# Vision-tower attention on one core: 64 tokens an image with the class token worked out once, two images on 128 partitions, scores as 32 x 64 array tiles

## The chip, the cores and the metric

The kernel is one program on one core of one Trainium2 chip. The metric is the time of one execution in microseconds (us); runs of a program of this kind agree within about 0.3%. A core has TensorE (PE; matmuls, its results go to the eight banks of PSUM), VectorE (DVE), ScalarE (ACT), GpSimd (POOL, which reads and writes SBUF only), and SyncE (SP), which here issues the DMA transfers. Each engine runs its own instructions in order; they wait for each other on semaphores. The profile splits TensorE in two: PE is the matmul, PEld the load of the stationary operand ahead of it.

## What is computed

There are 64 images. For each, a state-space tokenizer gives 64 rows of 512 numbers; one class token, the same for every image, is put in front. Then one attention layer (16 heads of 32, causal) and one feed-forward layer with experts follow, each on a layer norm and added to its input:

```python
h = _L0_tok_ref(...)                                   # (64 images, 64 tokens, 512)
h = concatenate([broadcast_to(cls_tok, ...), h], 1)    # (64, 65, 512)
h = h + _L0_attn_ref(_layernorm(h), Wq, bq, Wk, bk, Wv, bv, Wo, bo)
h = h + _L0_ffn_ref(_layernorm(h), ...)

# _L0_attn_ref
Q, K, V = proj(Wq, bq), proj(Wk, bk), proj(Wv, bv)     # (b, 16, s, 32)
scores = einsum('bhqd,bhkd->bhqk', Q, K) / 32 ** 0.5
scores = where(causal, -inf, scores)                   # key after query is masked
attn = softmax(scores)
ctx = einsum('bhqk,bhkd->bhqd', attn, V)
out = einsum('bsd,ed->bse', ctx, Wo) + bo
```

The first query sees only the first key, so the class token's own attention output is its value, projected by Wo. It is the same for all images.

## The kernel before

The program has three phases, one behind the other with a barrier between: `tokenizer_phase`, `attention_phase`, `expert_phase`. Rows pass between them through HBM: `tokens` (64, 65, 512) and `mixed` (64, 65, 512). The change is in the attention phase; the other two only lose or gain the class row in `tokens`.

Weights are kept as two f16 halves (`attn_hi`, `attn_lo`, scaled by 64), and activations too (`b_x_hi`, `b_x_lo`; `c_hi`, `c_lo`), so each f32 product is three f16 matmuls: high by high, low by high, high by low. Scores, turns and contexts are done in f32.

The attention phase takes four images at a time, a quad; there are 16 quads. For a quad the 4 x 65 tokens lie side by side as 260 columns, features on partitions. `run_quads` has quad 0 by itself, then a hardware loop of six turns with two quads each (quads 1 to 12), then quads 13, 14 and 15 by themselves. Work is software-pipelined: while the images of quad q are scored, the projections of quad q+1 and the output of quad q-1 run in between. The units are:

- `xt`: turns of the normed rows to feature-major (L852), 4 units of 4 turns;
- `q`, `k`, `v`: projections (L870), each 4 units of 12 matmuls with 260 moving columns;
- `vt`: turns of the values back to token-major (L876), since contexts need keys on partitions;
- `ct`: turns of the contexts to feature-major (L859); `wo`: the output projection (L870); `ot`: turns of its result to token-major (L882), which VectorE adds to the residual rows (L752).

Between them, for every image b of the quad: four bf16 matmuls write the causal mask (L907), four f32 matmuls add the scores (L910), each with 32 x 4 features on the 128 rows of the array and the keys of four heads as 260 columns. GpSimd makes these columns block-diagonal beforehand (`k_diag`, L681). VectorE takes the maximum (L802) and subtracts it (L804), ScalarE takes exp (L724), VectorE sums (L808), TensorE turns the 16 heads' 65 x 65 probabilities (L917), ScalarE and VectorE copy half each out of PSUM (L727, L810), TensorE multiplies by the values (L928, 16 matmuls of 65 x 65 by 65 x 32), VectorE scales by one over the sum (L827). Layer-norm statistics are VectorE's (L765) and the inverse root GpSimd's (L672).

PSUM: banks 0 to 3 scores and turned probabilities, bank 4 contexts, banks 5 to 7 the units in turn. SP loads the rows of quad q+3 in quad q, stores a quad's output, waits for that store, then loads the next residual into the same buffer, then a sixteenth of the experts' weights, which ScalarE and VectorE split into halves (L732, L819).

## Time and profile before

| | |
|---|---|
| median of 3 runs | 3409.06 us (3404.04 to 3409.73) |
| span of the profiled execution | 3408.7 us |
| tokenizer phase, from the start to the first DMA of attention | 471.9 us |
| attention phase, to the first DMA of the experts' phase | 866.7 us |
| experts' phase | 2070.1 us |
| TensorE busy over the span | 3262.8 us, 96% |
| VectorE, ScalarE, GpSimd busy | 52%, 29%, 6% |
| TensorE's granted clock, mean over the span | 0.974 of full speed |

The profiled execution has no time of its own beside its span; its span of 3408.7 us is 0.4 us under the median, so numbers read from the trace can be set against the median as they are. Busy TensorE in this table means that some matmul is under way; matmuls overlap (a 260-column one shows 278 ns and the next starts 111 ns later), so what a matmul costs is read from start to start, in order of time.

### The profile page before, as it was taken

How to read it: one execution, taken by the hardware profiler on the slowest of the kernel's cores; microseconds unless marked ns; L12 is line 12 of the kernel's file. 1: busy time of each engine (PE TensorE's matmuls, PEld its weight loads, DVE VectorE, ACT ScalarE, POOL GpSimd, SP SyncE). 2: the span in 40 equal slices, each digit the busy share in tenths (PEclk: the TensorE clock that was granted, in tenths of full speed). 3: DMA queues.
4: the chain of work that ended last, by engine and by line, in shares of the span. 5: the costliest groups of instructions: out<-in, count | busy, mean ns of one | idle time of the engine just before them, and what ended most of it. 6: DMA issues, size and time to landing. Idle time of an engine off the chain costs nothing.

```text
span 3408.7 us, 77596 instructions
## 1 busy us (share of the span) xinstructions
PE 3262.8 (96%) x33844; PEld 3071.7 (90%) x33844; DVE 1762.2 (52%) x3413; ACT 973.1 (29%) x1909; POOL 198.7 (6%) x137
## 2 busy tenths in 40 slices
PE   7999979999999996999999999999999999999999
PEld 6889857888888885999999999999999999999999
DVE  5655535676667763744444444444444444444443
ACT  4444422333333331422222222222222222222222
POOL 1101001111111110000000000000000000000000
PEclk9999988999999996999999999999999999999999
DMA  1210120111111112200000000000000000000000
GB/s 52 56 47 23 32 58 14 52 41 37 52 43 35 51 39 57 99 12 17 17 17 7 17 12 17 17 14 9 17 12 17 17 11 13 17 12 17 17 7 11
DMA packets 40379, 94.34 MB, mean 28 GB/s; under 512 B 3660, under 2 KB 4493, under 8 KB 39021
## 3 DMA queue, kind: packets, MB, share of 16 engines
q1 hardware_dynamic: 40045, 89.02, 9.5%
q8 instruction: 316, 5.18, 0.6%
q14 instruction: 18, 0.15, 0.0%
HBM read 63.58 MB, written 25.56 MB: 26 GB/s over the span
## 4 chain that ended last, share of the span: by engine, by line
PE 57%; DVE 1%; issue 1%; ACT 0%; DMA 0%; SPq 0%; POOL 0%; DVEq 0%; POOLq 0%
PE ps_ffn L1381 19%; PE ps_ffn L1382 18%; PE ps_ffn L1383 18%; DVE f_rest_lo L1227 1%; PE ps_ffn L1490 1%; PE ps_ffn L1440 0%; PE ps_ffn L1480 0%; PE ps_ffn L1453 0%; PE ps_ffn L1452 0%; PE ps_ffn L1451 0%; DVE f_y L1314 0%; ACT f_y_hi L1168 0%; DVE f_gate L1307 0%; DMA f_select<-in_select 0%; DVE f_y_lo L1316 0%
## 5 line engine op out<-in xcount | busy, mean ns | idle before, releaser
L1381 PE MATMUL ps_ffn<-f_x_hi,arena 128*128 128x208 f16 x1600 | 405.7, 254 | 35.4 <-issue 34.9
L1382 PE MATMUL ps_ffn<-f_x_lo,arena 128*128 128x208 f16 x1600 | 405.7, 254 | 0.0
L1383 PE MATMUL ps_ffn<-f_x_hi,arena 128*128 128x208 f16 x1600 | 405.6, 254 | 0.0
L1168 ACT ACTIVATE f_y_hi<-f_y 128x416 f16<-128x416 f32 x280 | 153.9, 550 | 670.1 <-DVE f_y L1314 670.1
L1381 PE MATMUL ps_ffn<-f_am_hi,arena 128*128 128x208 f16 x1280 | 323.7, 253 | 0.9 <-DVE f_am_lo L1300 0.9
L1382 PE MATMUL ps_ffn<-f_am_lo,arena 128*128 128x208 f16 x1280 | 323.7, 253 | 0.0
L1383 PE MATMUL ps_ffn<-f_am_hi,arena 128*128 128x208 f16 x1280 | 323.6, 253 | 0.0
L1314 DVE SCALAR_TENSOR_TENSOR f_y<-ps_ffn,f_gate 128x416 f32<-128x416 f32 x280 | 165.7, 592 | 301.1 <-PE ps_ffn L1383 238.6
L1307 DVE TENSOR_TENSOR f_gate<-f_gate,f_weight 128x416 f32<-128x416 f32 x280 | 165.0, 589 | 256.9 <-ACT f_gate L1165 253.8
L1381 PE MATMUL ps_ffn<-f_sum_hi,f_rest_hi 128*128 128x208 f16 x1120 | 283.1, 253 | 0.0
L1383 PE MATMUL ps_ffn<-f_sum_hi,f_rest_lo 128*128 128x208 f16 x1120 | 282.9, 253 | 0.0
L1382 PE MATMUL ps_ffn<-f_sum_lo,f_rest_hi 128*128 128x208 f16 x1120 | 282.8, 253 | 0.0
L1316 DVE TENSOR_TENSOR f_y_lo<-f_y,f_y_hi 128x416 f16<-128x416 f32 x280 | 166.0, 593 | 172.4 <-ACT f_y_hi L1168 172.4
L1381 PE MATMUL ps_ffn<-f_x_hi,f_rest_hi 128*128 128x208 f16 x960 | 242.5, 253 | 1.1 <-ACT f_gate L1165 1.1
L1383 PE MATMUL ps_ffn<-f_am_hi,f_rest_lo 128*128 128x208 f16 x960 | 242.5, 253 | 0.0
L1382 PE MATMUL ps_ffn<-f_am_lo,f_rest_hi 128*128 128x208 f16 x960 | 242.5, 253 | 0.0
L1382 PE MATMUL ps_ffn<-f_x_lo,f_rest_hi 128*128 128x208 f16 x960 | 242.5, 253 | 0.0
L1381 PE MATMUL ps_ffn<-f_am_hi,f_rest_hi 128*128 128x208 f16 x960 | 242.5, 253 | 0.0
L1383 PE MATMUL ps_ffn<-f_x_hi,f_rest_lo 128*128 128x208 f16 x960 | 242.5, 253 | 0.0
L1165 ACT ACTIVATE f_gate<-ps_ffn 128x416 f32<-128x416 f32 x280 | 143.2, 511 | 324.9 <-PE ps_ffn L1383 322.5
L870 PE MATMUL ps_attn<-b_x_hi,attn_hi 128*128 128x260 f16 x768 | 214.4, 279 | 1.1 <-DVE b_x_lo L745 1.1
L870 PE MATMUL ps_attn<-b_x_hi,attn_lo 128*128 128x260 f16 x768 | 213.0, 277 | 0.0
(231 smaller groups left out, 8181.9 us busy)
## 6 DMA issues: line engine op xcount, KB each, us to landing
f_stage<-in_w_ffn SPq DMA_DIRECT2D x20, 448.0 KB, 4.4
b_rows<-tokens SPq DMA_DIRECT2D x16, 520.0 KB
resid<-tokens SPq DMA_DIRECT2D x16, 520.0 KB
mixed<-resid SPq DMA_DIRECT2D x16, 520.0 KB
f_rows<-mixed SPq DMA_DIRECT2D x20, 416.0 KB
f_resid<-mixed SPq DMA_DIRECT2D x20, 416.0 KB
out<-f_resid SPq DMA_DIRECT2D x20, 416.0 KB
b_stage<-in_w_ffn SPq DMA_DIRECT2D x16, 513.0 KB, 3.8
```

Of the source, the lines that this page charges most:

```text
L870: last = mm(out[:, 0:T], a[:, m, k, j * P:(j + 1) * P], x[:, k], start=k == 0 and i == 0, stop=k == KT - 1 and i == 2)
L1165: cp(gate[:], bank(2 * par), ACT.Silu, scale=W_UNSCALE).then_inc(S["silu"], 1)
L1168: cp(y_hi[:, par, slot], src, ACT.Copy).then_inc(S["yhi"], 1)
L1227: stt(lo, stage[:, c % STAGES, 0:width], W_SCALE, hi, ALU.mult, ALU.subtract).then_inc(S["wlo"], 1)
L1307: tt(gate[:], gate[:], weight[:, slot].unsqueeze(1).broadcast_to([P, 2, T]), ALU.mult).then_inc(S["scaled"], 1)
L1314: stt(dst, bank(2 * par + 1), W_UNSCALE, gate[:], ALU.mult, ALU.mult).then_inc(S["y"], 1)
L1316: tt(y_lo[:, par, slot], dst, y_hi[:, par, slot], ALU.subtract).then_inc(S["ylo"], 1)
L1381: mm(out_ap, hi, x, start=start, stop=False, skip_group_check=skip)
L1382: mm(out_ap, hi, xl, start=False, stop=False, skip_group_check=skip)
L1383: return mm(out_ap, lo, x, start=False, stop=stop, skip_group_check=skip)
L1490: last = nc.tensor.transpose(ps[0:TR, DOWN + u, k * P:(k + 1) * P], o_t[:, k, u * TR:(u + 1) * TR], eye32[:])
```

## The change

Tokens and rows. `tokens` becomes (64, 64, 512), without the class row. Two images of 64 tokens fill 128 partitions; a quad is two such tiles of 128 tokens, 256 columns. The phase begins with one pass over the class token: its normed row, its key, its value, its output row (`cls_token`, `cls_rest`). The row goes to `mixed[:, 0]` by one DMA. From then on each token's key is taken relative to the class token's key (`key_bias` = bias minus `cls_key`) and each value relative to its value (`value_bias`), so that the class key's score is 0 and its value's share is already in `cls_out`, which GpSimd adds to the residual rows ahead (`seed`). In the softmax the maximum is taken with 0, and exp(-max) is put beside the 16 heads and added to their sums.

Matmuls. Keys and queries are projected as before, two 256-column units in one bank. Values and output are projected across: the tokens are the stationary operand and the weights the 512 moving columns, so that the result is token-major. This takes away the turns `vt` and `ot`. Contexts come out feature-major, since `v_diag` (two heads' values on a block diagonal, 64 columns) is stationary and the turned probabilities move; this takes away `ct`. Scores are 32 f32 matmuls a tile, each on 32 rows and 64 columns of the array, one for each head and image; `k_diag` and GpSimd's part in it go. Probabilities are turned two heads at a time, 128 x 128. The probabilities are scaled by one over the sum before they are turned, by GpSimd (`scale`). Output is added to the residual by one VectorE instruction a tile.

The core of the diff, with the order of the quad on TensorE:

```diff
-    QB = 4
-    QUADS = IMAGES // QB
-    T = QB * S
+    QUADS = IMAGES // 4
+    TILES = 2
+    T = TILES * P
...
+                def scale(m, t):
+                    pool.wait_ge(s_recip, m + 1)
+                    nc.gpsimd.tensor_tensor(heads(t), heads(t),
+                                            recip[:, t].unsqueeze(2).broadcast_to([P, HEADS, S]),
+                                            ALU.mult).then_inc(s_scaled, 1)
+
+                def seed(n, t):
+                    pool.wait_ge(s_resid[t], n * 16 + 16)
+                    nc.gpsimd.tensor_tensor(resid[:, t], resid[:, t], cls_out[:], ALU.add).then_inc(s_seeded, 1)
...
+                def quad(q, par, prev, nxt, nxt2):
+                    if prev:
+                        seed(q, 0)
+                    if nxt2:
+                        root(q + 3)
+                    scale(q * TILES + 1, 1)
+                    if prev:
+                        seed(q, 1)
+                    if nxt:
+                        scale(q * TILES + 2, 0)
...
+                def values(n, t, par):
+                    dve.wait_ge(s_vp, count(n, t, TILES))
+                    for i in range(2):
+                        src = work(f"v{t}")[i * S:(i + 1) * S].rearrange("p (h e d) -> p h e d", e=2, d=DK)
+                        add = value_bias[i * S:(i + 1) * S].rearrange("p (h e d) -> p h e d", e=2, d=DK)
+                        for e in range(2):
+                            last = stt(v_diag[e * S:(e + 1) * S, par, t, i, :, e * DK:(e + 1) * DK], src[:, :, e],
+                                       W_UNSCALE, add[:, :, e], ALU.mult, ALU.add)
+                    last.then_inc(s_v, 1)
...
-                        for t in range(KT):
-                            mm(ps[0:S, SCORES + t, 0:G * S], eye_bf[:], causal[:], start=True, stop=False)
-                        pe.wait_ge(s_diag, count(q, b, QB))
-                        for t in range(KT):
-                            last = mm(ps[0:S, SCORES + t, 0:G * S], q_t[:, par, t, b * S:(b + 1) * S],
-                                      k_diag[:, t].rearrange("p g k -> p (g k)"), start=False, stop=True)
+                def score(m, t):
+                    for g in range(G):
+                        mm(ps[:, g, 0:half], eye_bf[:], causal[:], start=True, stop=True)
+                    for k in range(KT):
+                        for i in range(2):
+                            cols = slice(t * P + i * S, t * P + (i + 1) * S)
+                            for g in range(G):
+                                lanes = slice(g * DK, (g + 1) * DK)
+                                last = mm(ps[i * S:(i + 1) * S, g, k * S:(k + 1) * S], q_t[lanes, k, cols],
+                                          k_t[lanes, k, cols], start=False, stop=True, skip_group_check=True)
+                    last.then_inc(s_scores, 1)
...
+                def contexts(m, t, par):
+                    pe.wait_ge(s_pt_act, m + 1)
+                    pe.wait_ge(s_pt_dve, m + 1)
+                    for i in range(2):
+                        for p in range(PAIRS):
+                            b = p % 2 * S
+                            last = mm(ps[b:b + S, CTX, p // 2 * P + i * S:p // 2 * P + (i + 1) * S],
+                                      v_diag[:, par, t, i, p], probs_t[:, p, i * S:(i + 1) * S], start=True, stop=True)
+                    last.then_inc(s_ctx, 1)
...
+                    pe.wait_ge(s_shift, m + 1)
+                    score(m + 1, 1)
+                    if nxt:
+                        pe.wait_ge(s_xlo, count(q + 1, 1, TILES))
+                        pe.wait_ge(s_v, count(q, 1, TILES))
+                        key_unit(0)
+                        if prev:
+                            pe.wait_ge(s_wo, count(q - 1, 0, TILES))
+                        key_unit(1)
+                        query_unit(0)
+                    pe.wait_ge(s_shift, m + 2)
+                    turn_probs(m, 0)
...
+                        out_unit(q - 1, 1)
+                        pe.wait_ge(s_clo, m)
...
+                    contexts(m, 0, par)
...
+                        score(m + 2, 0)
+                        value_unit(0)
+                        value_unit(1)
...
+                        x_turned(q + 2, 0)
+                    if nxt:
+                        pe.wait_ge(s_shift, m + 3)
+                    turn_probs(m + 1, 1)
+                    if nxt2:
+                        pe.wait_ge(s_v, count(q + 1, 0, TILES))
+                        x_turned(q + 2, 1)
+                        pe.wait_ge(s_xlo, count(q + 2, 0, TILES))
+                    else:
+                        pe.wait_ge(s_wo, count(q - 1, 1, TILES))
+                    out_unit(q, 0)
+                    if nxt:
+                        pe.wait_ge(s_v, count(q + 1, 1, TILES))
+                    contexts(m + 1, 1, par)
```

On TensorE, where one image's contexts end and the next image's scores begin, the program before has these rows (L870 projections lie around them, L876 turns values):

```order
L870 MATMUL ps_attn<-c_hi,attn_lo 128x260
L876 MATMUL ps_attn<-b_eye,v_t 65x128 [waits b_vt_copied_D]
L876 MATMUL ps_attn<-b_eye,v_t 65x128 x3
L928 MATMUL ps_attn<-v_rows,probs_t 65x32 [waits b_contexts_normed,b_probs_t_dve,b_probs_t_act]
L928 MATMUL ps_attn<-v_rows,probs_t 65x32 x15
L907 MATMUL ps_attn<-causal,b_eye_bf 65x260 [waits b_probs_t_dve,b_probs_t_act]
L907 MATMUL ps_attn<-causal,b_eye_bf 65x260 x3
L910 MATMUL ps_attn<-k_diag,q_t 65x260 [waits b_key_blocks]
L910 MATMUL ps_attn<-k_diag,q_t 65x260 x3
```

The changed program has these at the same place, once for a tile of two images (L998 contexts, L975 mask, L981 scores, L948 the values' projection):

```order
L998 MATMUL ps_attn<-probs_t,v_diag 64x64 [waits b_probs_t_dve,b_probs_t_act,b_values]
L998 MATMUL ps_attn<-probs_t,v_diag 64x64 x15
L975 MATMUL ps_attn<-causal,b_eye_bf 128x256 [waits b_keys,b_queries,b_shifted]
L975 MATMUL ps_attn<-causal,b_eye_bf 128x256 x3
L981 MATMUL ps_attn<-k_t,q_t 64x64 x32
L948 MATMUL ps_attn<-attn_hi,b_x_hi 128x512
```

Four score matmuls of 260 columns have become 32 of 64 columns, for two images instead of one, and the wait for `k_diag` is gone.

Later in the quad the changed TensorE program has two turns of the normed rows (L932) around the turn of the probabilities (L988), and behind them the output projection with its waits:

```order
L932 MATMUL ps_attn<-b_eye,b_normed 128x128 [waits b_normed]
L932 MATMUL ps_attn<-b_eye,b_normed 128x128 x3
L988 MATMUL ps_attn<-b_eye,probs 128x128 [waits b_probs_scaled,b_shifted]
L988 MATMUL ps_attn<-b_eye,probs 128x128 x7
L932 MATMUL ps_attn<-b_eye,b_normed 128x128 [waits b_normed,b_values]
L932 MATMUL ps_attn<-b_eye,b_normed 128x128 x3
L948 MATMUL ps_attn<-attn_hi,c_hi 128x512 [waits b_context_low,b_x_low]
```

The first output matmul waits for `b_x_low`, the low half of the rows just turned, because both use bank 6.

On VectorE the program before has this for one image (L802, L804 the softmax's first half, L747 copies of turned values, L808 the sums, L810 the copy of turned probabilities):

```order
L802 TENSOR_REDUCE top<-ps_attn 65x16 [waits b_scores]
L804 TENSOR_TENSOR probs<-ps_attn,top 65x1040 [waits b_maxima]
L740 ISA
L747 COPY v_rows<-ps_attn 65x512 [waits b_vt_products]
L740 REGISTER_ALU
L747 COPY v_rows<-ps_attn 65x512 [waits b_vt_products]
L808 TENSOR_REDUCE sums<-probs 65x16 [waits b_exponentials]
L810 COPY probs_t<-ps_attn 65x520 [waits b_probs_turned]
```

In the changed program the same engine has this between a tile's scores and the low half for which TensorE's output projection waits (L820 to L825 the softmax's first half, L812 the values with their bias, L830 to L834 the sums, L804 the low half):

```order
L820 TENSOR_REDUCE top<-ps_attn 128x16 [waits b_scores]
L821 ISA
L822 TENSOR_SCALAR top<-top 128x16 [waits b_maxima]
L823 REGISTER_ALU
L824 TENSOR_SCALAR probs<-top 128x16 [waits b_maxima]
L825 TENSOR_TENSOR probs<-ps_attn,top 128x1024
...
L830 TENSOR_REDUCE sums<-probs 128x16 [waits b_exponentials]
L832 TENSOR_TENSOR sums<-sums,probs 128x16 [waits b_softmax_sums]
L834 RECIPROCAL recip<-sums 128x16 [waits b_softmax_sums]
...
L804 TENSOR_TENSOR b_x_lo<-ps_attn,b_x_hi 128x4x128 [waits b_x_high]
```

The rows left out are the eight L812 instructions, four before the sums and four behind them; the low half comes after all of them.

## Rows read from the trace of the kernel before

**Rows 1.** Busy time of each engine in one undisturbed quad: us, busy and (count), PEclk, DMA.
```profile
1154.63:1202.23 47.60, 47.36 (x499) 41.40 (x498) 34.93 (x57) 16.92 (x34) 8.75 (x5) 1.00 0.17 46
```

**Rows 2.** SP's DMA issues in order of time: start, us, engine, line, what.
```profile
471.90 0.40 SPq L621 DMA_DIRECT2D b_rows<-tokens  x1
...
1202.23 0.34 SPq L636 DMA_DIRECT2D mixed<-resid  x1
1206.75 0.32 SPq L639 DMA_DIRECT2D resid<-tokens  x1
...
1249.61 0.34 SPq L636 DMA_DIRECT2D mixed<-resid  x1
...
1338.61 0.32 SPq L1095 DMA_DIRECT2D f_rows<-mixed  x1
```

**Rows 3.** TensorE in order of time, where quad 0 begins.
```profile
508.77 0.63 PE L907 MATMUL ps_attn<-causal,b_eye_bf 65*65 65x260 bf16 x4 [1.39 <-DVE b_x_lo L745]
```

**Rows 4.** TensorE in order of time, one image of that quad.
```profile
1155.34 0.61 PE L907 MATMUL ps_attn<-causal,b_eye_bf 65*65 65x260 bf16 x4
1155.79 1.92 PE L910 MATMUL ps_attn<-k_diag,q_t 128*65 128x260 f32 x8
1157.54 0.27 PE L870 MATMUL ps_attn<-b_x_hi,attn_hi 128*128 128x260 f16 x1
...
1158.88 0.41 PE L852 MATMUL ps_attn<-b_eye,b_normed 65*128 65x65 f32 x4
...
1162.14 1.16 PE L917 MATMUL ps_attn<-b_eye,probs 65*65 65x65 f32 x16
1163.14 0.41 PE L852 MATMUL ps_attn<-b_eye,b_normed 65*128 65x65 f32 x4
...
1165.39 2.03 PE L928 MATMUL ps_attn<-v_rows,probs_t 65*65 65x32 f32 x32
1167.26 0.61 PE L907 MATMUL ps_attn<-causal,b_eye_bf 65*65 65x260 bf16 x4
```

**Rows 5.** TensorE in order of time, 16 turns of 128 x 128 f32 in the first phase.
```profile
54.94 1.91 PE L423 MATMUL ps_tok<-eye,wide 128*128 128x128 f32 x16
56.69 0.28 PE L426 MATMUL ps_tok<-drive,eye 128*128 128x4 f32 x2
```

**Rows 6.** TensorE in order of time: short matmuls of the third phase, and its 32-row ones.
```profile
1447.02 0.19 PE L1451 MATMUL ps_ffn<-arena,f_x_hi 128*104 128x8 f16 x1
1447.07 0.19 PE L1452 MATMUL ps_ffn<-arena,f_x_hi 128*104 128x8 f16 x1
...
1557.53 0.25 PE L1383 MATMUL ps_ffn<-f_sum_hi,f_rest_lo 128*128 128x208 f16 x1
1557.72 0.53 PE L1480 MATMUL ps_ffn<-f_route_hi,f_select 32*128 32x208 f16 x4
```

**Rows 7.** VectorE by line in the attention phase: count, busy, mean ns, idle before.
```profile
L802 DVE TENSOR_REDUCE top<-ps_attn 65x16 f32<-65x1040 f32 x64 | 79.2, 1237 | 93.6 <-PE ps_attn L910 93.6
L752 DVE TENSOR_TENSOR resid<-ps_attn,resid 65x512 f32<-65x512 f32 x64 | 43.3, 682 | 28.2 <-PE ps_attn L882 28.2
```

**Rows 8.** ScalarE and GpSimd by line in the attention phase.
```profile
L724 ACT ACTIVATE probs<-probs 65x1040 f32<-65x1040 f32 x64 | 67.7, 1058 | 25.1 <-DVE probs L804 25.1
...
L681 POOL TENSOR_TENSOR k_diag<-k_t,own_head 128x1040 f32<-128x1040 f32 x64 | 123.8, 1934 | 539.7 <-PE ps_attn L910 532.3 <-ACT k_t L702 7.4
L672 POOL TENSOR_TENSOR b_rstd<-b_var_eps,b_minus_half 65x4 f32<-65x4 f32 x16 | 16.1, 1005 | 143.5 <-DVE b_var_eps L779 143.5
```

**Rows 9.** TensorE's idle stretches: waits at the loop's turn, the clock behind one, two single waits.
```profile
PE ps_attn L907 <- issue: 14.3, 5, 3.1
...
769.00:772.00 3.00, 3.00 (x9) 1.46 (x8) 0.00 (x0) 0.00 (x0) 0.00 (x0) 0.50 0.41 100
...
1258.44 1.16 PE L917 MATMUL ps_attn<-b_eye,probs 65*65 65x65 f32 x16 [1.52 <-ACT probs L724]
...
1268.71 2.02 PE L917 MATMUL ps_attn<-b_eye,probs 65*65 65x65 f32 x16 [3.21 <-ACT probs L724]
```

More of the change, by code:

```diff
@@ L770, in ln_stats @@
+                def ln_stats(call, src, tiles):
+                    for t in range(tiles):
+                        last = nc.vector.bn_stats(stats[:, t], src[:, t])
+                    last.then_inc(s_stats, 1)
+                    dve.wait_ge(s_stats, call + 1)
                     tt(mean[:], stats[:, :, 1], stats[:, :, 4], ALU.add)
```

710 lines of the change are left out of this document (390 added, 320 removed).

## The prediction

> **What bounds the kernel now.** I first look at where the attention phase lies. SP's issues [rows 2] give its ends: the first load at 471.90 us, the first load of the experts' phase at 1338.61, so 866.7 us. Nothing outside it changes in amount, so the forecast is 866.7 us replaced by a new number. Then the windows: in a quad that runs undisturbed, from one store to the next, TensorE is busy 47.36 of 47.60 us at granted clock 1.00, VectorE 34.9, ScalarE 16.9, GpSimd 8.7 [rows 1]. TensorE is the bound, and only TensorE's time counts as long as the others' chains stay shorter.
>
> What an instruction costs there is read from start to start [rows 4]. Four masks take 0.45 us (1155.34 to 1155.79), the four scores 1.75 (to 1157.54; each f32 matmul shows as two records, so 0.219 a record), 12 projection matmuls of 260 columns 1.34 (to 1158.88, 0.1117 each), 16 turns of probabilities 1.00 (0.0625 each), 16 context matmuls 1.87 (0.117 each, 0.058 a record). Turns with 128 moving columns cost 1.75/16 = 0.109 [rows 5]. A quad is 4 x (0.45 + 1.75 + 1.00 + 1.87) = 20.3, 192 projections = 21.4, 32 small turns at 0.0625 = 2.0, 32 at 0.109 = 3.5: 47.2 us, and the trace has 47.6. So the account is complete and I may price the new quad the same way.
>
> The rest of the phase: 36.9 us until quad 0's scores begin [rows 2, 3]; 740.8 us from there to the store at 1249.61, which falls within a microsecond of the start of quad 15; 89.0 us from there to 1338.61. Of the 740.8, 14 quads take 47.6, quad 0 some 48, and the remainder, 26.4 us, is the loop's five inner turns at 5.3 us each. The waits show it: L907 waits for "issue" five times, 14.3 us in all, 2.9 each, and behind it the clock is at 0.50 for a while, which costs the rest [rows 9].
>
> **The change on TensorE, for one quad.** Keys and queries: 96 matmuls of 256 columns, 0.1117 x 256/260 = 0.110, 10.6 us. Values and output: 48 of 512 columns, 0.220 each, 10.6. Together 21.1, as before. Masks: 8 at 0.111 = 0.9. Turns: 16 of probabilities and 8 of rows, all with 128 columns, 24 x 0.109 = 2.6. Contexts: 32 f32 matmuls with 64-column stationary operands. The nearest row is the old context matmul, 0.117 for a 65-column one, and its 32 moving columns become 64, which at 260 columns in 0.438 would stream in 0.108, still below 0.117; so 3.7. They alternate between two column halves of the array; if these overlap wholly it is 1.9. I take 3.7.
>
> Scores: 64 f32 matmuls, 128 records, each with a stationary operand of 32 rows and 64 columns. No row shows array tiles side by side. The upper end is one after the other at the context record's 0.058: 7.5 us. The lower end is all eight tiles at once, 7.5/8 = 0.9. Two different matmuls in the trace start as little as 0.05 us apart [rows 6], which for 128 records is 6.1, with a full array and 104 columns to load. I take 5.0: below both rows, since tiles on other rows of the array need not wait for each other's operands, but nearer to them than to the lower end.
>
> Going to a 32-row operand costs something too: the step from L1383 to L1480 is 0.19 us where the 208-column matmuls otherwise follow at 0.09 [rows 6], so 0.1 a switch. A tile's scores and a tile's contexts each switch in and out, eight switches a quad, 0.8 us. The Trainium skill's page TensorEngine Tiling (Array Packing), section Tiling Modes, says that changing the tiling mode drains TensorE, which speaks against small tiles between full matmuls; the row agrees that there is a price, and bounds it at a sixth of what the tiles save.
>
> Sum: 21.1 + 0.9 + 2.6 + 3.7 + 5.0 + 0.8 = 34.1 us, against 47.2. Ends: 28.2 and 36.6.
>
> **What becomes late next.** VectorE's work a quad is two softmaxes on 128 partitions instead of four on 65. A 1040-column pass costs 1.24 us, of 1024 columns 1.22; a 512-column one from PSUM 0.68 [rows 7], which I take for the statistics of a tile too. Six passes 7.3, nine of 512 columns (turned copies 2, low halves 4, output adds 2, and the normed rows as one) 6.1, values eight instructions of 256 columns on 64 partitions at about 0.40 (bounds 0.34, half of the 512-column row, and 0.68) 3.2, statistics and small ones 3.5, the weights' low half 1.2: about 22 us of 34. GpSimd has two scalings, priced by the 1040-column product at 1.93 [rows 8], two seeds of half that, one root of 1.0: 7 us.
>
> So no engine is full, but one wait appears. Count from the end of the scores of the next quad's first tile. VectorE: two passes and two small ones 3.0, four values 1.6, sums and two small ones 1.7 (exp, 1.06 [rows 8], is over by then), four values 1.6 with the gaps between, and then the low half of the turned rows 0.7: 8.8 us. TensorE meanwhile: values' projections 5.3, turns 0.44 + 0.87 + 0.44: 7.0. Its output projection waits for that low half, so it stands 1.7 us in every quad. Behind it are the output projection, contexts, scores and the next keys. The other covers are wide: from a tile's scores to its turn TensorE has over 20 us of other work, while softmax, exp and scaling take 10. A period is 34.1 + 1.7 = 35.8 us.
>
> **The ends of the phase.** In front, the class token adds a chain in which little overlaps: 12 values' and 12 output matmuls of 512 columns at low clock (twice 0.22) 10.5 us, 48 key matmuls of 4 columns at 0.1 about 4.8, and four hops through ScalarE and VectorE, about 3.5: 18.8 more than the 36.9 before, 55.7. Quad 0 lacks one output projection (2.6) and waits once for a whole front half of the softmax (3.0): 36.2. Loop turns as before, 26.4. At the end, TensorE stood waiting from the second image of quad 15 on, because nothing was left to put between (two of these waits are in [rows 9]). Now: scores 2.9, softmax of the last tile with exp and scaling 8, turn and copy 1.8, one output projection at low clock 5.2, contexts 3.8, halves 1.4, last projection 5.2, add 0.7: 29.0. Store and hand-over 4.7 as before.
>
> Sum: 55.7 + 36.2 + 14 x 35.8 + 26.4 + 29.0 + 4.7 = 653.2 us. Against 866.7 that is 213.5 less, and the execution 3408.7 - 213.5 = 3195.2. The profiled execution is 0.4 us under the median of 3409.06, so I forecast 3195.
>
> **Rivals.**
>
> A: the tiles overlap. For it: scores go round four row groups and four banks, contexts round two column halves. Against it: nothing in the trace starts closer than 0.05 us. Then scores 0.9 and contexts 1.9 take 5.9 us off a quad; 15 quads make 88, and the time is 3107. The skill's same page and section says that tiles operate independently and load and multiply in parallel; by it this is the case to expect.
>
> B: the tiles run one after the other and the waits are longer. Scores 7.5 (+2.5); values at 0.55 each instead of 0.40 make VectorE's chain 1.2 longer, and some more of it shows at the other waits, 2 in all. 4.5 x 15 = 67: 3262. Nothing in the trace speaks against it; it is also the case in which "array tiles" changes only the work and not the rate.
>
> C: the residual's round trip. Store, wait for it, load, seed on GpSimd; and behind the seed in GpSimd's queue stand the inverse root and the scaling, and behind the root VectorE's normed rows. Store to next load took 4.5 us before (1202.23 to 1206.75) [rows 2]. By my count the seed of tile 0 ends just as the root is asked for. Each further microsecond delays the quad until some 5 of slack in the later turn are used; with 5 beyond that, 3270.
>
> D, slower than before: the low clock. A wait of 1.52 us left TensorE at full rate (the 16 turns behind it took 1.16), one of 3.21 us left it at half (2.02) [rows 9]. My 1.7 us wait in every quad lies just above the first. If it trips the clock, or if matmuls on a part of the array don't hold it up, part of each quad runs at the 1.2 GHz level. Each quad may lose 213.5/15 = 14.2 us before all is gone, that is 42% of its 34.1 us at the low level. At half of them the loss is 17 a quad, 256 in all: 3451. Against it: the old loop's turns start at 0.50 as well, and its quads still run at 1.00 [rows 1, 9].
>
> **Chances.** Forecast (3165 to 3225) 0.42, A 0.27, B 0.21, C 0.04, D 0.03, anything else 0.03. The unknown costs give 3107 to 3262, C 3270; the range of 3115 to 3275 leaves out some of A and all of D. Changes under 0.2% couldn't be told from none by the spread of the runs; faster 0.95, same 0.01, slower 0.04.
>
> **What would show it.** Starts of two score records 0.03 to 0.05 us apart; below 0.02 is A, 0.058 is B. 64 score and mask instructions of a tile in about 2.9 us. Stores of equal tiles 36 us apart outside the loop's turn. One wait of about 1.7 us a quad, of the output projection on VectorE's low half. First scores 55 us after the phase begins. A granted clock of 1.00 in the steady quads; anything less there makes me wrong, as does a period set by VectorE or GpSimd.

## The result, and the profile after

The changed kernel takes 3070.39 us (median of 4 runs, 3066.92 to 3075.4) against 3409.19 us for the kernel before, run beside it (3404.04 to 3409.73). The ratio is 0.9001, 95% interval 0.8983 to 0.9019. The gain is 339 us where 213.5 had been forecast, and 3070 lies below the range of 3115 to 3275. So the sign was right and the size was too small by 125 us. The profiled execution has a span of 3073.6 us.

First the ends of the attention phase. Of the changed kernel, SP's first and last issue that bound it (start, us, engine, line, what):

```profile
471.66 0.35 SPq L605 DMA_DIRECT2D cls_in<-in_cls_rows  x1
...
1001.78 0.38 SPq L1256 DMA_DIRECT2D f_rows<-mixed  x1
```

The phase takes 530.1 us, against 866.7 [rows 2] and a forecast of 653.2: 336.6 us less. The experts' phase behind it is 1.7 us longer (3073.6 - 1001.8 = 2071.8 against 2070.1), within what executions differ by. Everything is in the attention phase.

A steady quad of the changed kernel, from one tile's contexts to the same point a quad later (window, us; busy time and count of PE, PEld, DVE, ACT, POOL; granted clock, DMA share, GB/s), to be set beside [rows 1]:

```profile
735.60:766.10 30.50, 28.75 (x370) 20.71 (x368) 23.45 (x43) 9.80 (x17) 7.21 (x5) 1.00 0.24 69
```

47.60 us have become 30.50. The forecast was 35.8. TensorE is still the fullest engine (28.75 us), but it now stands idle for 1.75 us of each quad. VectorE has 23.45 us of work (forecast about 22), GpSimd 7.21 (7), and the clock is 1.00, so rival D is out.

TensorE in order of time inside such a quad (start, us, line, out<-in, stationary rows*columns, moving operand, count, idle before and its releaser), to be set beside [rows 4]:

```profile
750.71 0.38 PE L948 MATMUL ps_attn<-attn_lo,c_hi 128*128 128x512 f16 x1
751.02 1.15 PE L998 MATMUL ps_attn<-probs_t,v_diag 128*64 128x64 f32 x32
752.10 0.61 PE L975 MATMUL ps_attn<-causal,b_eye_bf 128*128 128x256 bf16 x4
752.64 0.91 PE L981 MATMUL ps_attn<-k_t,q_t 32*64 32x64 f32 x64
753.49 0.39 PE L948 MATMUL ps_attn<-attn_hi,b_x_hi 128*128 128x512 f16 x1
...
758.68 0.60 PE L932 MATMUL ps_attn<-b_eye,b_normed 128*128 128x128 f32 x4
759.12 1.04 PE L988 MATMUL ps_attn<-b_eye,probs 128*128 128x128 f32 x8
759.99 0.60 PE L932 MATMUL ps_attn<-b_eye,b_normed 128*128 128x128 f32 x4
...
762.34 0.39 PE L948 MATMUL ps_attn<-attn_hi,c_hi 128*128 128x512 f16 x1 [1.75 <-DVE b_x_lo L804]
```

Read from start to start. A tile's 64 score records take 0.85 us (752.64 to 753.49), 13.3 ns each on average. Its 32 context records take 1.08 us, 34 ns each on average. Four masks take 0.54. The step from the last full matmul to the contexts is 0.31 where L948 follows itself after 0.22, so going over to a smaller operand costs 0.09. Turns are as priced: 0.44 for four, 0.87 for eight. And the output projection waits 1.75 us for VectorE's low half, the one wait that had been forecast, at the size that had been forecast.

The front of the phase in the changed kernel, TensorE in order of time:

```profile
479.19 1.12 PE L932 MATMUL ps_attn<-b_eye,b_normed 128*128 128x128 f32 x4 [16.15 <-DMA causal<-in_causal]
...
481.73 0.19 PE L940 MATMUL ps_attn<-b_x_hi,attn_hi 128*128 128x4 f16 x1 [1.42 <-DVE b_x_lo L855]
...
483.03 0.59 PE L948 MATMUL ps_attn<-attn_hi,b_x_hi 128*128 128x512 f16 x1
...
493.54 0.61 PE L948 MATMUL ps_attn<-attn_hi,c_hi 128*128 128x512 f16 x1 [4.55 <-DVE c_lo L869]
...
500.65 0.28 PE L940 MATMUL ps_attn<-b_x_hi,attn_hi 128*128 128x256 f16 x1 [1.84 <-DVE b_x_lo L804]
...
517.19 0.60 PE L975 MATMUL ps_attn<-causal,b_eye_bf 128*128 128x256 bf16 x4
...
552.51 0.61 PE L975 MATMUL ps_attn<-causal,b_eye_bf 128*128 128x256 bf16 x4
```

Here are 45.5 us to quad 0's first mask (forecast 55.7) and 35.3 for quad 0 (36.2). Quad 0 in one window:

```profile
517.19:552.51 35.32, 29.94 (x426) 21.83 (x423) 27.70 (x52) 11.12 (x19) 6.55 (x4) 0.90 0.05 16
```
 The 48 key matmuls with four moving columns take 1.30 us, 27 ns each, where 4.8 us had been put down.

The end of the phase, TensorE again:

```profile
977.13 0.61 PE L975 MATMUL ps_attn<-causal,b_eye_bf 128*128 128x256 bf16 x4
...
981.45 1.89 PE L988 MATMUL ps_attn<-b_eye,probs 128*128 128x128 f32 x8 [2.86 <-DVE probs L825]
...
987.82 1.09 PE L988 MATMUL ps_attn<-b_eye,probs 128*128 128x128 f32 x8
989.40 0.38 PE L948 MATMUL ps_attn<-attn_hi,c_hi 128*128 128x512 f16 x1 [0.49 <-DVE c_lo L843]
...
992.09 1.15 PE L998 MATMUL ps_attn<-probs_t,v_diag 128*64 128x64 f32 x32
994.83 0.38 PE L948 MATMUL ps_attn<-attn_hi,c_hi 128*128 128x512 f16 x1 [1.59 <-DVE c_lo L843]
```

From quad 15's first mask to the next phase's load it is 24.65 us, where 29.0 + 4.7 had been put down.

Last, the loop's turns. The waits for "issue" of [rows 9] are gone from TensorE's list. What went with them is seen in the DMA queues over the loop, once for each kernel (queue, kind: packets, MB, share). Changed kernel, 560 to 950 us:

```profile
q8 instruction: 8, 0.13, 0.2%
```

Kernel before, 560 to 1250 us:

```profile
q8 instruction: 65, 1.06, 0.6%
```

Queue 8 brings instructions. Before, some ten or eleven packets came in every turn of the loop; in the changed kernel none comes on this queue between 603 and 920 us.

The account of the attention phase, in us:

| term | forecast | measured | difference |
|---|---|---|---|
| to quad 0's first mask | 55.7 | 45.5 | -10.2 |
| quad 0 | 36.2 | 35.3 | -0.9 |
| quads 1 to 14 | 14 x 35.8 = 501.2 | 424.6 | -76.6 |
| loop turns | 26.4 | 0 | -26.4 |
| quad 15 and the end | 33.7 | 24.65 | -9.1 |
| sum | 653.2 | 530.1 | -123.1 |

### The profile page after: what moved, and what is told of

The parts are those of the page before. It is cut to its first block, busy times and chain, and to the rows that moved or that the text cites. A ratio compares the mean times of both kernels' runs of the same rounds, so it can differ in the third digit from the quotient of the medians.

```text
span 3073.6 us, 72887 instructions
## 1 busy us (share of the span) xinstructions
PE 2934.1 (95%) x31876; PEld 2718.9 (88%) x31876; DVE 1581.2 (51%) x3207; ACT 858.7 (28%) x1655; POOL 177.7 (6%) x139
## 3 DMA queue, kind: packets, MB, share of 16 engines
q1 hardware_dynamic: 41297, 89.47, 10.2%
## 4 chain that ended last, share of the span: by engine, by line
PE 64%; DVE 2%; issue 1%; ACT 0%; DMA 0%; SPq 0%; POOL 0%; DVEq 0%; POOLq 0%
PE ps_ffn L1542 21%; PE ps_ffn L1543 20%; PE ps_ffn L1544 20%; DVE f_rest_lo L1388 1%; PE ps_ffn L1651 1%; PE ps_ffn L1601 0%; PE ps_ffn L1641 0%; PE ps_ffn L1614 0%; PE ps_ffn L1613 0%; PE ps_ffn L1612 0%; DVE f_y L1475 0%; ACT f_y_hi L1329 0%; DVE f_gate L1468 0%; DVE f_y_lo L1477 0%; DMA f_select<-in_select 0%
## 5 line engine op out<-in xcount | busy, mean ns | idle before, releaser
L1542 PE MATMUL ps_ffn<-f_x_hi,arena 128*128 128x208 f16 x1600 | 405.7, 254 | 36.2 <-issue 35.7
L1542 PEld LDWEIGHTS ps_ffn<-f_x_hi,arena 128*128 128x128 f16 x1600 | 157.5, 98 | 40.7 <-issue 39.8
L1542 PE MATMUL ps_ffn<-f_y_hi,arena 128*128 128x208 f16 x640 | 161.7, 253 | 0.0
```

What stands on the lines that cost most here:

```text
L1542: mm(out_ap, hi, x, start=start, stop=False, skip_group_check=skip)
```

## The experiments

The theory from the traces: (1) the small score tiles overlap across the four row groups of the array, the contexts across two column halves, and this is the 5.3 us a quad; (2) the turns cost nothing since the loop's body got shorter; (3) the one wait is VectorE's order of work. Rivals: scores are quick merely because their matmuls are small; the old turns' cost came from the DMA traffic of that moment; the wait is for a longer chain that an order can't change.

**Scores row group by row group.**

```diff
-                    for k in range(KT):
-                        for i in range(2):
-                            cols = slice(t * P + i * S, t * P + (i + 1) * S)
-                            for g in range(G):
+                    for g in range(G):
+                        for i in range(2):
+                            cols = slice(t * P + i * S, t * P + (i + 1) * S)
+                            for k in range(KT):
```

> The 32 score matmuls of a tile in another order: all eight of one row group and column half one after the other, instead of going round the four row groups. Theory (the four row groups run side by side only if successive matmuls lie on different ones): a score record goes from 0.0133 to 0.053 to 0.058 us, a tile's scores from 0.85 to 3.4 to 3.7, and 32 tiles cost 82 to 92 us: 3153 to 3163 us. Rival (a 32 x 64 operand is quick by itself, whatever its neighbour): 3070.

Measured: 3130.08 us (3126.49 to 3130.89), ratio 0.9197 (0.9176 to 0.9217), some 60 us over the changed kernel; the attention phase is 59.0 us longer. TensorE in this run, the group of 64 and then its last four records and its last one from narrower windows:

```profile
747.05 2.69 PE L981 MATMUL ps_attn<-k_t,q_t 32*64 32x64 f32 x64
...
749.35 0.39 PE L981 MATMUL ps_attn<-k_t,q_t 32*64 32x64 f32 x4
...
749.52 0.22 PE L981 MATMUL ps_attn<-k_t,q_t 32*64 32x64 f32 x1
749.67 0.39 PE L948 MATMUL ps_attn<-attn_hi,b_x_hi 128*128 128x512 f16 x1
```

The same 64 records, in another order, take 2.62 us instead of 0.85, 41 ns each on average instead of 13.3. 32 pairs of images by 1.77 us are 57 us, so nearly the whole loss is in these rows, and the rival is out. On one tile of the array records start 58 ns apart (749.35 to 749.52 for the last four), the very price of the old context record. The loss came out below the expected 82 to 92 us for another reason: each array tile gets only four matmuls, eight records, in a row, and read record by record the next tile's first one starts 6 ns behind the fifth of these eight. So a part still overlaps at each of the seven changes. One thing these orders can't tell apart: each row group also writes a PSUM bank of its own, so going round the row groups is going round the banks.

**The two column halves in turn, within a row group.**

```diff
-                    for k in range(KT):
-                        for i in range(2):
-                            cols = slice(t * P + i * S, t * P + (i + 1) * S)
-                            for g in range(G):
+                    for g in range(G):
+                        for k in range(KT):
+                            for i in range(2):
+                                cols = slice(t * P + i * S, t * P + (i + 1) * S)
```

> The same with the two column halves alternating within one row group. If column halves run side by side as row groups do, a record costs 0.027 to 0.030 us, a tile 1.7 to 1.9, and the kernel gains 27 to 34 us over 3070: about 3100. If they do not, because both halves are fed through the same rows, it is as slow as the order by row group: 3153 to 3163. If neither matters: 3070.

Measured: 3092.31 us (3091.13 to 3094.14), ratio 0.9086 (0.9065 to 0.9107). TensorE in this run:

```profile
765.27 1.56 PE L981 MATMUL ps_attn<-k_t,q_t 32*64 32x64 f32 x64
766.77 0.39 PE L948 MATMUL ps_attn<-attn_hi,b_x_hi 128*128 128x512 f16 x1
```

1.50 us for two images, 23.4 ns a record. Column halves overlap as well, although both write the same bank: the two of them take a record each per 58 ns, and here too the changes of row group overlap a little. With all eight tiles in turn, the changed kernel, the first 32 of the 64 records start within 0.27 us, near the 58/8 = 7.3 ns that eight tiles side by side would give; the other 32 take 0.43 to the last start. Why the second half is slower, these runs don't tell.

**Contexts half by half.**

```diff
-                        for p in range(PAIRS):
+                        for p in (*range(0, PAIRS, 2), *range(1, PAIRS, 2)):
```

> Contexts (128 rows by 64 columns) in another order: four of one column half, then four of the other, instead of alternating. Theory (0.034 us a record instead of the old 0.058 comes from the other half's operand being loaded meanwhile): 32 records a tile go from 1.08 to 1.6 to 1.9 us, 32 tiles cost 17 to 25 us: 3087 to 3095. Rival (the 64-column operand is just cheaper here): 3070.

Measured: 3083.86 us (3082.6 to 3085.34), ratio 0.906 (0.9039 to 0.908), some 13 us more. TensorE in this run, again with the last four records from a narrower window:

```profile
756.39 1.54 PE L998 MATMUL ps_attn<-probs_t,v_diag 128*64 128x64 f32 x32
...
757.54 0.40 PE L998 MATMUL ps_attn<-probs_t,v_diag 128*64 128x64 f32 x4
757.87 0.50 PE L975 MATMUL ps_attn<-causal,b_eye_bf 128*128 128x256 bf16 x3
```

1.48 us instead of 1.08, 46 ns a record on average instead of 34. On one half records start 58 ns apart (the last four lie between 757.54 and 757.71), as priced from the 65-column operand. In the changed kernel two records start 7 ns apart and the next two 52 ns later, so the two halves overlap wholly. The expectation of 17 to 25 was too high since this order, too, overlaps at its three changes of half.

**The low half ahead of the second values.** Only VectorE's order changes:

```diff
                         softmax_back(m + 2, 0)
-                        values(q + 1, 1, 1 - par)
                     if nxt2:
                         x_low(q + 2, 0)
+                    if nxt:
+                        values(q + 1, 1, 1 - par)
```

> VectorE computes the low half of the first turned tile before the second tile's values instead of behind them; nothing else. Theory (TensorE's 1.75 us wait in every quad is this chain): the wait falls to 0.0 to 0.3 us, 14 times 1.5 to 1.7, so 21 to 24 us less: 3046 to 3049. Rival (another wait takes its place, for the values or the copy of the turned probabilities before the contexts): 3060 to 3070.

Measured: 3046.62 us (3043.5 to 3047.07), ratio 0.8948 (0.8927 to 0.8968), 24 us less. The attention phase is 508.8 us against 530.1, 21.3 less; the rest is within what executions differ by. This beats both kernels. A quad of this run:

```profile
739.75:768.63 28.88, 28.78 (x370) 20.73 (x369) 23.48 (x42) 9.81 (x17) 7.19 (x5) 1.00 0.24 73
```

30.50 has become 28.88 and TensorE is busy for 28.78 of it. The wait was an order of work.

**Four quads in a turn of TensorE's loop.** The loops of the other engines stay as they are.

```diff
-            with eng.Fori(0, (QUADS - 4) // 2) as i:
-                quad(i * 2 + 1, 1, True, True, True)
-                quad(i * 2 + 2, 0, True, True, True)
+            with eng.Fori(0, (QUADS - 4) // (4 if four else 2)) as i:
+                for k in range(4 if four else 2):
+                    quad(i * (4 if four else 2) + (k + 1), (k + 1) % 2, True, True, True)
...
-                run_quads(pe, prologue, quad, epilogue)
+                run_quads(pe, prologue, quad, epilogue, four=True)
```

> The changed kernel with TensorE's loop turning every four quads instead of two, three turns instead of six; the work and its order are the same. Its body is then about 2950 matmul and load instructions instead of 1474. Theory (before, a body of some 2000 and more was fetched anew in every turn, and its first instructions came late; the changed body of 1474 stays in the engine's buffer): 16 KB instruction packets come back inside the loop, and the two inner turns cost 3 to 5 us each: 6 to 10 us slower, 3076 to 3080, with idle time of TensorE put down to issue at two places. Rival (the old turn's idle time was a collision with the 1 MB of loads issued there): packets may come, but no idle time, and 3070.

Measured: 3086.94 us (3085.13 to 3089.48), ratio 0.9058 (0.9045 to 0.907), 16.5 us more for two inner turns. TensorE's waits in the loop of this run (us in total, times, longest), and the instruction queue:

```profile
PE ps_attn L975 <- issue: 6.1, 2, 3.1
PE ps_attn L981 <- issue: 3.9, 2, 2.0
```

```profile
q8 instruction: 41, 0.67, 0.7%
```

The same work in fewer and longer turns brings the turn's wait back, 5.0 us in two pieces; the quad in which it falls takes 37.9 us where the others take 30.5. The expectation was 6 to 10 us for both turns together, so the mechanism stands and its size was put too low by half. The instruction packets are back as well. The reading is that the code of a new turn has to be fetched when TensorE jumps back and no longer holds it. The changed body has 736 matmul records and as many loads of the stationary operand, that of the kernel before 992 and 992, this one some 2940 in all.

The Trainium skill (Runtime: NRT & Kernel Launch, Instruction fetch mechanics) says that TensorE's instruction memory holds 2048 instructions and is refilled in blocks of 256, and that a taken branch to a block outside the current window of two stalls for its fetch. If the whole memory is taken as what a branch can reach, a body of 1472 records stays and one of 1984, with branches and waits on top, may not; the three traces agree with that. With a window of two blocks the changed body would stall as well, and its trace shows neither a packet of queue 8 nor a wait for issue between 603 and 920 us.

**The kernel before with TensorE's loop written out.**

```diff
-            with eng.Fori(0, (QUADS - 4) // 2) as i:
-                quad(i * 2 + 1, 1, True, True, True)
-                quad(i * 2 + 2, 0, True, True, True)
+            if flat:
+                for n in range(1, QUADS - 3):
+                    quad(n, n % 2, True, True, True)
+            else:
+                with eng.Fori(0, (QUADS - 4) // 2) as i:
...
```

> The kernel before with TensorE's loop written out, no branch, the other engines' loops kept. Theory (the five inner turns cost 5.3 us each, by a fetch behind the branch and the low clock that follows): 26 us less than 3409, so 3383, and no idle time put down to issue. Rival (straight code must be fetched too, and the loads at that place delay it the same): 3409.

Measured: 3382.62 us (3376.34 to 3384.85), ratio 0.9928 (0.9912 to 0.9943) to the kernel before, 26 us less. No mask (here L911) waits for "issue" any more. Instruction packets still come all the time, 56 between 560 and 1250 us against 65 before, so it is the jump back and not the packets that made TensorE wait, and the loads issued at that place are the same in both. So 26 of the 339 us are no gain of tiles or of removed turns: they were there to be had by code layout alone.

**Masks ahead of the contexts**, on top of the low half first. TensorE's order in a tile was contexts, masks, scores; now it is masks, contexts, scores.

```diff
+                def masks():
                     for g in range(G):
                         mm(ps[:, g, 0:half], eye_bf[:], causal[:], start=True, stop=True)
...
                     pe.wait_ge(s_pt_dve, m + 1)
+                    if mask:
+                        masks()
```

> The low half first, as in the run before, and each tile's four mask matmuls placed ahead of the contexts instead of between contexts and scores. The array then goes from full operands to the contexts' 64-column ones, from these straight to the scores' 32-row ones, and back: three changes a tile instead of four. Theory: a change costs 0.09 to 0.10 us each time (the step from L948 to L998 is 0.31 us where L948 follows itself at 0.22), so one less in each of some 30 tiles gives 3 us: about 3043.5, with contexts and scores together 1.08 + 0.85 = 1.93 us and the masks in 0.44 instead of 0.54. Rival: what I read as the price of a change is the first small operand's own load, which has to be waited for wherever it stands; then contexts and scores together take 2.03 us and the time stays at 3046.6 within 1 us. As the masks now wait for the copies of the turned probabilities, which the contexts waited for anyway, no wait should be added.

Measured: 3053.78 us (3047.99 to 3059.21), ratio 0.8947 (0.8934 to 0.8961): the same ratio as with the low half alone. The attention phase is 3.6 us longer (512.4 against 508.8). TensorE in this run:

```profile
749.45 0.39 PE L949 MATMUL ps_attn<-attn_hi,c_hi 128*128 128x512 f16 x1 [0.33 <-DVE b_x_lo L804]
...
751.83 0.38 PE L949 MATMUL ps_attn<-attn_lo,c_hi 128*128 128x512 f16 x1
752.05 0.60 PE L976 MATMUL ps_attn<-causal,b_eye_bf 128*128 128x256 bf16 x4
752.58 1.15 PE L1005 MATMUL ps_attn<-probs_t,v_diag 128*64 128x64 f32 x32
753.66 0.91 PE L986 MATMUL ps_attn<-k_t,q_t 32*64 32x64 f32 x64
754.50 0.28 PE L941 MATMUL ps_attn<-b_x_hi,attn_hi 128*128 128x256 f16 x1
```

```profile
740.09:768.99 28.90, 28.57 (x370) 20.90 (x369) 23.47 (x43) 9.82 (x17) 7.20 (x5) 1.00 0.26 73
```

From L949 at 751.83 to L941 at 754.50 it is 2.67 us; with masks in the middle it was 2.78 (two switches of 0.09 and 0.10, now one). TensorE's work is down from 28.78 to 28.57, as the theory has it. But the quad is still 28.90: the first wait for VectorE's low half is back with 0.33 us. The gain was made and given back. My "no wait should be added" was wrong: the contexts come half a microsecond later behind the masks, and what reads them on VectorE (L843) stands ahead of the next tile's maxima. The longer phase comes for the most part, 2.9 us, from three other quads that take 29.6 to 30.0 us. In one of them the wait for the low half is 1.06 us, and a small step of VectorE's chain takes 0.90 us instead of 0.18 while GpSimd adds to the residual (602.57 to 603.85):

```profile
602.98 0.90 DVE L832 TENSOR_TENSOR sums<-sums,probs 128x16 f32<-128x16 f32 x1
```

**The identity alone**, on top of that. TensorE's first turn no longer waits for all five constants.

```diff
-                sp.dma_start(eye32[:], eye32_d).then_inc(s_const, 16)
+                sp.dma_start(eye32[:], eye32_d).then_inc(s_eye, 16)
...
-                    dve.wait_ge(s_const, 80)
+                    dve.wait_ge(s_const, 64)
...
-                    pe.wait_ge(s_const, 80)
+                    pe.wait_ge(s_eye, 16)
                     pe.wait_ge(s_normed, 1)
                     turn(work("xt0"), normed[:, 0]).then_inc(s_cls_pe, 1)
+                    pe.wait_ge(s_const, 64)
```

> As the run before it, and the first turn of the class token's rows waits for the identity and these rows alone, not for all five constants. In the trace of after TensorE's first turn of the phase starts at 479.2 us, released by the causal mask's load, while the normed rows are done at 477.7. Theory: the class token's chain is the path of the front of the phase, so all 1.5 to 1.8 us are saved: about 3042. Rival: the chain has slack behind the first key matmuls (the values' row bias lands as late), or the first rows of quad 0 are what is late; then less than 0.5 us is saved.

Measured: 3051.74 us (3047.36 to 3055.83), ratio 0.8944 (0.8932 to 0.8957): no difference that can be told. The attention phase is 510.1 us. TensorE's first turn in this run:

```profile
477.93 0.45 PE L934 MATMUL ps_attn<-b_eye,b_normed 128*128 128x128 f32 x1 [15.05 <-DVE b_normed L799]
```

It starts 6.4 us after the phase does, against 7.8 in the run before (477.21 - 469.38), so 1.4 us were won there. But quad 0's first key matmul starts 28.9 us after it against 29.3: 0.4 is left. The 12 values' matmuls, 0.43 apart at the lower clock level, came sooner, the clock rose no sooner with them, and so more of them ran at the lower level. On time this is the rival's case.

**VectorE takes the scores first**, on top of both.

```diff
-                    context_low(m, 0)
                     if nxt:
                         softmax_front(m + 2, 0)
+                    context_low(m, 0)
+                    if nxt:
```

> As the kernel with the identity alone (masks before the contexts, low half first), and VectorE takes the maxima and differences of the next quad's first tile (L820 to L825) ahead of the low half of the contexts (L843). Theory: after the low half went first, VectorE's chain from these scores to that low half (L820 ... L804) sets the period beside TensorE; moving the masks ahead of the contexts made L843 0.4 us later, and it stands in VectorE's order in front of L820, so the 0.22 us that TensorE saved a quad came back as a wait of 0.33 us for L804. With L843 behind, L820 starts with the end of the scores, about 0.45 us sooner; the wait goes, and the quad takes 28.9 - 0.2 = 28.7 us, 3 us in all: 0.1% below the kernel before it. Rival: another wait in the same loop (the turned probabilities, GpSimd's scaling) stands right behind; then the quad stays at 28.9.

Measured: 3050.75 us (3049.74 to 3054.52), ratio 0.8956 (0.8944 to 0.8968). The forecast gain is not there. TensorE and VectorE in this run:

```profile
780.63 0.39 PE L951 MATMUL ps_attn<-attn_hi,c_hi 128*128 128x512 f16 x1 [0.53 <-DVE b_x_lo L805]
```

```profile
773.10 1.23 DVE L821 TENSOR_REDUCE top<-ps_attn 128x16 f32<-128x1024 f32 x1 [1.60 <-PE ps_attn L988]
...
775.79 0.68 DVE L844 TENSOR_TENSOR c_lo<-ps_attn,c_hi 128x512 f16<-128x512 f32 x1
```

The maxima start 0.95 us after the scores do instead of 1.35, 0.40 sooner. But the contexts' low half, which had partly filled the 1.60 us in which VectorE waits for the scores, now stands inside the chain to the low half and takes 0.60 of it. 0.60 - 0.40 = 0.20: the wait went from 0.33 to 0.53, and the quad from 28.90 to 29.1. My step was wrong, and its size confirms what it was about: VectorE's chain from a tile's scores to that low half sets the quad, beside TensorE.

**The low half first once more**, on the same chip as the run before. The edit is that of the fourth experiment.

> The kernel with nothing but the low half first once more, beside the run before on the same chip, since the three small edits behind it are worth 0.1% each. By the traces so far (attention phase 508.8 us here, 510.1 with masks first and the identity alone) it is within 2 us of that kernel, and by the theory some 3 us slower than the run before. Rival: the phase is as long in both.

Measured: 3046.29 us (3044.87 to 3050.35), ratio 0.8944 (0.8932 to 0.8956), so 4.5 us under the run before, where I had expected it 3 us over. The quads are 28.9 against 29.1 us, 2.6 us in 13 of them. Another 1 us or so are single quads lengthened as in the run with the masks ahead, two there and one here; the rest isn't assigned. By one moved line this kernel is 10.6% under the kernel before. The two with the masks ahead have the same ratio (0.8947 and 0.8944), so time alone doesn't tell the three apart; by the attention phases, 508.8 and 507.0 us against 512.4 and 510.1, the moved line by itself is no worse.

## Why the prediction was wrong, step by step

The step that failed is the price of the small matmuls: scores and contexts were taken as nearly one after the other, and they run side by side. That is 76.6 us of the 123.1 by which the phase was missed. The three terms carried over from the kernel before, the loop's turns, the front and the end, are 45.7 more.

- **Scores, the largest error: 5.0 us a quad forecast, 1.70 measured.** The step "Two different matmuls in the trace start as little as 0.05 us apart" took the spacing of full-array matmuls as nearly the floor for array tiles. It is no floor for them: 13.3 ns a record. (Nor was it the closest pair in that trace: L1451 at 1446.90 and L1452 at 1446.93 lie 0.03 apart.) One array tile by itself does take the 58 ns that were put at the upper end; the order that keeps to one array tile for four matmuls (+57 us) shows that the overlap is the cause. The page TensorEngine Tiling (Array Packing) of the Trainium skill, section Tiling Modes, that tiles load and multiply in parallel, was right and I had it as a rival at 0.27 only.
- **Contexts: 3.7 forecast, 2.17 measured.** The prediction named the case, 1.9 if the two halves overlap wholly, and took the other. They do overlap wholly, two records per 58 ns. The price of 58 ns for one half was right.
- **Switches: 0.8 forecast, 0.4 measured as counted here.** Going over to smaller operands costs 0.09 to 0.10 each time, two for each of the two pairs of images in a quad. The way back has no term of its own, but it isn't free: read record by record, the next full matmul or mask starts 0.15 us behind the last small record, where small records on one array tile follow at 0.058, and this lies inside the 0.85 and 1.08. Counted as eight switches at 0.1, the term would be about right, and scores and contexts smaller. Masks before contexts takes one switch away and gains 0.11.
- These three are 3.3 + 1.5 + 0.4 = 5.2 of the 5.3 us between 35.8 and 30.5. The other terms stand: projections 20.9 (96 x 0.109 and 48 x 0.216; forecast 21.1), masks 0.9, turns 2.6, the wait 1.75 (1.7).
- **Quad 0: 36.2 forecast, 35.3 measured, by luck.** It has the cheap scores and contexts too, some 5 us less. TensorE waits 3.7 us there for the first half of the softmax, and behind that wait it runs at the lower clock level for a time (0.90 in the mean, 29.94 us busy), which takes nearly 4 back. The forecast had no low clock in it.
- **Loop turns: 26.4 forecast, 0 measured.** "Loop turns as before" carried a cost over without asking what made it. The trace of before had the cause in reach: instruction packets through the whole loop. The change cut TensorE's body by a quarter, and the cost went altogether. A longer body brings it back, and writing the loop out takes it from the kernel before (26 us, as expected of that run). The 26.4 itself was right by two errors that cancel: the kernel before starts quad 1 at 568.03 and quad 15 at 1262.64, so quad 0 took 59.3 us there and not some 48, and quad 15 starts 13 us behind the store at 1249.61.
- **The front: 55.7 forecast, 45.5 measured.** 3.5 us are the four-column matmuls, 27 ns and not 100. About 1 is the class chain's rest: quad 0's keys start 14.3 us later in the phase than before (29.0 against 14.7), where 18.8 had been added. The remaining 5.7 are behind it: 16.5 us from the first key matmul to the first mask, 22.2 before. That stretch, too, I carried over. Window of the kernel before, then of the changed one:

```profile
486.60:491.00 4.40, 4.39 (x23) 3.14 (x24) 2.89 (x9) 0.48 (x1) 0.00 (x0) 0.56 0.10 23
```

```profile
500.60:517.19 16.59, 16.54 (x128) 12.66 (x129) 7.19 (x17) 3.59 (x9) 3.32 (x3) 1.00 0.13 40
```

  Before, the first 18 projections ran at the lower clock level (0.56 in the mean of this window); now the class token's matmuls run partly at it and the keys find 1.00. That is some 2 us. The turns of values gone from there are nearly 2 more (16 at 0.11), and the wait of 1.39 for the low half [rows 3] is gone. These readings are by rows alone; no run tests them.
- **The end: 33.7 forecast, 24.65 measured.** Scores, the last tile's softmax and all that runs beside it were put at 10.9 us and took 10.7 (977.13 to 987.82). What was too dear is behind it. The two last output projections were put at 5.2 each for the low clock; both ran at the full one, 2.6 each (12 at 0.216), and that is 5.2 of the 9.1 us. Contexts and halves had 5.2 and took 2.7 (992.09 to 994.83), and the add, the store and the hand-over had 5.4 and took 4.4.
- **Right:** TensorE's rate is the bound and no other engine is; the clock holds at 1.00 with a 1.75 us wait in each quad (rival D out); the residual's round trip is not seen (rival C out); values take 0.42 us each (L812, 1.72 for four) and not the 0.55 of rival B, which also wanted the tiles one after the other; VectorE's low half is the one wait, by its order (24 us gained by moving it, 21 to 24 expected).
- **Rival A** was the case, but its 3107 missed too, since it kept the turns, the front and the end of the forecast: 3195 - 88. These three errors, 45.7 us, were common to every case, so the range of costs did not hold them. Its own sizes were too low the other way, scores and contexts together 2.8 us a quad where 3.9 were measured.

## What to carry to other kernels

When small matmuls replace large ones, look at the order in which they go round the array before pricing them: the same 64 records took 0.85, 1.50 or 2.62 us by the order of three loops, although each array tile took 58 ns a record in all of them. A cost that is carried over "as before" needs a cause read from the trace, and the count of instructions in a hardware loop's body is one that a change of the work moves. When a single wait stands in a steady period, read what the waited-for engine does just ahead of the operation, and move that; but each later saving on TensorE must be checked against the chain that was just behind, for here it came back as a wait of 0.33 us. And a window of one steady quad doesn't show the odd long one: look at the lengths of all quads before a gain or a loss is called explained.

## What the runs showed of the hardware that was not expected

- f16 matmuls with a full 128 x 128 operand and four moving columns follow each other after 27 ns, at a granted clock of 0.50.
- An f32 matmul on 32 rows and 64 columns, 64 moving columns, at clock 1.00: a record every 58 ns on one array tile. Over a group of 64 records the mean is 41 ns with four matmuls in a row on each array tile, 23.4 with the two column halves in turn, 13.3 with the four row groups (and their banks) in turn as well. 128 rows and 64 columns: 58 ns on one half too, and two records per 58 ns with both halves in turn.
- Some of VectorE's instructions, the normed rows (L798) among them, cost more while GpSimd works. In the changed kernel, without and with GpSimd beside it (VectorE, then GpSimd at the second place):

```profile
491.88 1.00 DVE L798 TENSOR_SCALAR b_normed<-b_rows,b_mean,b_rstd 128x512 f32<-128x512 f32 x2 [0.81 <-POOL b_rstd L666]
...
741.75 1.11 DVE L793 SCALAR_TENSOR_TENSOR b_var_eps<-b_gap,b_spread 128x2 f32<-128x2 f32 x1
...
744.40 2.50 DVE L798 TENSOR_SCALAR b_normed<-b_rows,b_mean,b_rstd 128x512 f32<-128x512 f32 x2
```

```profile
741.55 1.29 POOL L676 TENSOR_TENSOR resid<-resid,cls_out 128x512 f32<-128x512 f32 x1 [10.30 <-DMA resid<-tokens]
...
744.57 2.05 POOL L670 TENSOR_TENSOR probs<-probs,recip 128x1024 f32<-128x1024 f32 x1 [0.92 <-DVE recip L834]
```

  The two L798 take 2.50 us instead of 1.00, and even L793, two elements a partition, takes 1.11 and ends as GpSimd's L676 does. The sum L830 is not slowed beside L676 (1.22 at 758.08, its mean is 1.22), nor are the values L812 beside L670 (1.73 for four at 759.83, against 1.72). In the changed kernel this costs nothing that was seen, since VectorE has slack there. It does where VectorE's chain sets the quad: in the run with the masks ahead, L832 of the long quad above stands in that chain.
